# Global attention: products with the values in rows of three tiles, sums evicted one tile later

## The chip, the cores and the metric

One core of a Trainium2 chip runs the whole program. The metric is the device time of one execution in microseconds, lower is better. TensorE (PE) multiplies, VectorE (DVE), ScalarE (ACT) and GpSimd (POOL) work on its results, and SyncE (SP) issues the DMAs. Each engine works through its own queue in order; they meet only at semaphores.

## What is computed

The reference normalizes x (4 x 1024 x 256), and adds to it the output of a global causal attention of 16 heads and the output of a network of two layers with local attention. The change touches the global attention alone:

```python
q = q / math.sqrt(D)                       # B = 4, H = 16, T = 1024, D = 16
scores = jnp.einsum('bhqd,bhkd->bhqk', q, k)
scores = jnp.where(causal[None, None], scores, jnp.float32(-jnp.inf))
attn = jax.nn.softmax(scores, axis=-1)
out = jnp.einsum('bhqk,bhkd->bhqd', attn, v)
...
return x + attention + local_layers
```

## The kernel before

The program has four stages one after the other: `project` (layer norm and projections of all four batches), `attend` (the global attention), `local_layers` (both local layers) and `finish`. In `attend` the 64 pairs of batch and head are worked off two at a time, so there are 32 head pairs; the code calls one `(i, j)`, with j running over RING = 4 and i over 8 turns. Turns 1 to 6 are a loop on the chip, the first and the last are unrolled. The two heads of a pair lie on partitions 0 to 63 and 64 to 127 of `qs` and `ks`, and their matmuls run side by side on two halves of the array's rows.

Each pair is done twice, in nine tiles of 512 columns a head:

- The first pass (`scores` of TensorE, L691) makes queries by keys into `ps_s`, four banks, so two tiles. VectorE (`scores`, L863) takes the maximum of each query out of it. This pass runs two pairs ahead of the second one.
- The maxima, negated, are transposed by TensorE (`turn_maxima`, L719), copied twice by ScalarE (`keep_maxima`, L824), split by POOL and sent by DMA into two extra rows of `qs`.
- The second pass (`scores_t`, L731) makes keys by queries with the maximum already subtracted, into `ps_t`. ScalarE (`exp_tile`, L808) takes the exponential of it, one instruction of 128 x 512 for each head, into one of six `prob` buffers. POOL sets the upper triangle of the diagonal blocks to zero (`mask_diagonal`).
- `weighted` (L743) multiplies `prob` by the values `vs`, which carry a column of ones for the sums, into the one bank `ps_o`, on 32 columns of the array for each of four groups. All nine tiles of a pair accumulate there.
- ScalarE copies `ps_o` out (`keep_sums`, L817), TensorE transposes it (`turn_output`, L724), ScalarE copies that (`keep_turned`), VectorE inverts the sums and POOL multiplies.

`ps_t` has three banks and each tile takes two of them in turn; `free_banks` (L704) makes TensorE wait until the last user of a bank has been read. For tile n that is the first exponential of tile n - 1; for tile 3 it is the copy of the maxima, which also go through `ps_t`, and for tile 5 the second exponential of tile 4. `weighted(0)` waits for `sums_ready` of the pair before, as it begins a new sum in `ps_o`. `exp_tile` waits until the values' product of six tiles ago is done.

The order of TensorE's queue is written out by hand in its `step` (L769): for each of the nine n it does scores_t(n) of this pair, scores(n) of the pair two further on, and weighted of the tile LAG = 2 before, which for n = 0 and 1 belongs to the pair before. The maxima follow at n = 2 and the output's transpose at n = 4. ScalarE's `step` (L840) has keep_sums behind the exponentials of n = 1, keep_maxima behind n = 2, keep_turned behind n = 4.

Of the kernel before, what the change touches and what calls it, by code (L numbers as in the profile page):

```python
# [115 lines left out]
def is_zero(n):  # L116

    return isinstance(n, int) and n == 0
# [294 lines left out]
TILES2 = len(SECOND_PASS)  # L413
MASKED = [0, 2, 4, 7, 8]
COLUMN_TILES = ((0, 3, 4, 7), (1, 2, 5, 6))
LAG = 2
HEADS2 = HC // 2
TWOS = UNITS // 2
RING = 4
TURNS = TWOS // RING  # L420
# [34 lines left out]
def columns_of(kt, a, c):  # L455


    tiles = [t for t in COLUMN_TILES[c] if on_diagonal(t, a) and t >= kt]
    return tiles, 2 * a + (tiles[0] != COLUMN_TILES[c][2 * a]) if tiles else 0


def number(i, j):

    return RING * i + j
# [13 lines left out]
def bank_of(kind, n=0, h=0):  # L478

    return units(kind, n)[h] % 3  # L480
# [42 lines left out]
def attend(nc, ctx, tensor, psum, sem, w_qkv, w_o, w_raw, weights_in, q_parts, k_parts, neg_max, attn_out,  # L523
# [42 lines left out]
    def is_last(i, j, n=1):  # L566
        return isinstance(i, int) and number(i, j) >= TWOS - n

    def is_start(i, j, n=1):
        return isinstance(i, int) and number(i, j) < n  # L570

    def shifted(i, j, n):
        return i + (j + n) // RING, (j + n) % RING
# [4 lines left out]
    def buffer_of(j, n):  # L578
        return prob[(TILES2 * j + n) % BUFFERS]

    with nc.Block() as block:
# [61 lines left out]
        def _(sp):  # L643
# [13 lines left out]
            def store_tile(b, n):  # L657

                sp.wait_ge(out_done, HEADS2 * (b + 1))
                sp.dma_start(attn_out[bass.ds(KT * b + COLUMN_TILES[n % 2][n // 2], 1)].rearrange("c p e -> p c e"),  # L660
# [29 lines left out]
        def _(pe):  # L690
            def scores(i, j, k):  # L691


                count = TILES2 * number(i, j) + k
                if not isinstance(count, int) or count >= 2:
                    pe.wait_ge(bank_used, 2 * (count - 1))
                for (t, _), k0, n, at in FIRST_PASS[k]:
                    for h in range(2):
                        r = slice(64 * h, 64 * h + ROWS)
                        mm = pe.matmul(ps_s[:, score_bank(j, k, h), at:at + n], qs[j][r, t * P:(t + 1) * P], ks[j][r, k0:k0 + n],  # L700
                                       start=True, stop=True)
                mm.then_inc(s_made, 1)
# [28 lines left out]
            def scores_t(i, j, n):  # L731

                free_banks(i, j, "tile", n)
                if n == 0:
                    pe.wait_ge(max_loaded[j], 32 * (i + 1))
                for (kt, _), lo, cols, at in SECOND_PASS[n]:
                    for h in range(2):
                        r = slice(64 * h, 64 * h + ROWS + 2)
                        mm = pe.matmul(ps_t[:, bank_of("tile", n, h), at:at + cols], ks[j][r, kt * P:(kt + 1) * P], qs[j][r, lo:lo + cols],  # L739
                                       start=True, stop=True)  # L740
                mm.then_inc(st_made, 1)

            def weighted(i, j, n):  # L743

                u = number(i, j)
                if n == 0:
                    pe.wait_ge(v_ready, u + 1)
                    if not is_zero(u):
                        pe.wait_ge(sums_ready, u)
                if n in MASKED:  # L750
                    pe.wait_ge(masked, len(MASKED) * u + MASKED.index(n) + 1)
                else:
                    pe.wait_ge(p_ready, 2 * (TILES2 * u + n + 1))
                for (kt, a), lo, cols, at in SECOND_PASS[n]:
                    for c in range(2):
                        tiles, place = columns_of(kt, a, c)
                        if not tiles:
                            continue
                        first, step_ = at + tiles[0] * P - lo, (tiles[-1] - tiles[0]) * P
                        for h in range(2):  # L760
                            g = 2 * c + h
                            held = buffer_of(j, n)[:, h, first:first + step_ + P]
                            if step_ > P:
                                held = held.rearrange("p (t n) -> p t n", n=P)[:, ::step_ // P, :]
                            mm = pe.matmul(ps_o[g * VW:(g + 1) * VW, place * P:(place + len(tiles)) * P], vs[j][:, h, kt, :],  # L765
                                           held, start=(kt, a) == (0, 0), stop=(kt, a) == ((7, 1), (5, 1))[c])
                mm.then_inc(pv_done, 1)

            def step(i, j):  # L769
                if not is_last(i, j, 2):  # L770
                    ia, ja = shifted(i, j, 2)
                    pe.wait_ge(loaded[ja], LOADS * (ia + 1))
                for n in range(TILES2):
                    scores_t(i, j, n)
                    if not is_last(i, j, 2):
                        scores(*shifted(i, j, 2), n)
                    if n >= LAG:
                        weighted(i, j, n - LAG)
                    elif not is_start(i, j):
                        weighted(*shifted(i, j, -1), TILES2 + n - LAG)  # L780
                    if n == 2 and not is_last(i, j):
                        free_banks(i, j, "maxima")
                        turn_maxima(*shifted(i, j, 1))
                    if n == 4 and not is_start(i, j):
                        free_banks(i, j, "output")
                        turn_output(*shifted(i, j, -1))
# [7 lines left out]
            for j in range(RING):  # L794
                step(0, j)
# [2 lines left out]
                    step(i, j)  # L798
            for j in range(RING):
                step(TURNS - 1, j)  # L800
            for n in range(LAG):
                weighted(TURNS - 1, RING - 1, TILES2 + n - LAG)
            pe.wait_ge(p_ready, 2 * TILES2 * TWOS)
            turn_output(TURNS - 1, RING - 1)

        @block.scalar
        def _(act):
            def exp_tile(i, j, n):  # L808

                count = TILES2 * number(i, j) + n  # L810
                act.wait_ge(st_made, count + 1)
                if not isinstance(count, int) or count >= BUFFERS:
                    act.wait_ge(pv_done, count - BUFFERS + 1)
                for h in range(2):
                    act.activation(buffer_of(j, n)[:, h], ps_t[:, bank_of("tile", n, h)], ACT.Exp).then_inc(p_ready, 1)  # L815

            def keep_sums(i, j):  # L817
                u = number(i, j)
                act.wait_ge(pv_done, TILES2 * (u + 1))
                if not is_start(i, j, 2):  # L820
                    act.wait_ge(out_turned, u - 1)
                act.activation(sums[j % 2][:], ps_o[:], ACT.Copy).then_inc(sums_ready, 1)  # L822

            def keep_maxima(i, j):  # L824

                u = number(i, j)
                act.wait_ge(max_turned, u + 1)
                if not is_zero(i):
                    act.wait_ge(max_stored[j], 16 * i)
                act.activation(max_rows[j][:], ps_t[0:2 * KT, bank_of("maxima"), 0:P], ACT.Copy)  # L830
                act.activation(max_parts[j][:, HI, :], ps_t[0:2 * KT, bank_of("maxima"), 0:P], ACT.Copy).then_inc(max_hi, 1)  # L831

            def keep_turned(i, j):
                u = number(i, j)
                act.wait_ge(out_turned, u + 1)
                if not is_start(i, j, 2):
                    act.wait_ge(out_done, u - 1)
                act.activation(turned[j % 2][:].rearrange("p t h w -> p (t h w)"), ps_t[:, bank_of("output"), :], ACT.Copy).then_inc(turned_kept, 1)

            def step(i, j):  # L840
                for n in range(TILES2):
                    exp_tile(i, j, n)
                    if n == LAG - 1 and not is_start(i, j):
                        keep_sums(*shifted(i, j, -1))
                    if n == 2 and not is_last(i, j):
                        keep_maxima(*shifted(i, j, 1))
                    if n == 4 and not is_start(i, j):
                        keep_turned(*shifted(i, j, -1))

            keep_maxima(0, 0)  # L850
            for j in range(RING):
                step(0, j)
            with act.Fori(1, TURNS - 1) as i:
                for j in range(RING):
                    step(i, j)
            for j in range(RING):
                step(TURNS - 1, j)
            keep_sums(TURNS - 1, RING - 1)
            keep_turned(TURNS - 1, RING - 1)
# [1075 lines left out]
```

## Time and profile before

| | us |
|---|---|
| median of 3 runs | 2045.23 |
| lowest and highest | 2038.64, 2062.5 |
| profiled execution | 2053.15 |
| its span, first to last instruction | 2051.4 |
| TensorE busy in the span | 1802.6 (88%) |
| VectorE busy | 1481.5 (72%) |
| ScalarE busy | 1199.7 (58%) |
| POOL busy | 858.2 (42%) |
| granted clock of TensorE, mean | 0.945 |

The shares are averages over four stages; what the change is worth is read from its own stage. Times in the profile are microseconds from the first instruction, unless marked ns. A clock of 1 is the full 2.4 GHz. Ends of matmuls are modelled, starts are recorded. "L739" is line 739 of the kernel: there scores_t is made, at L700 the first-pass scores, at L765 the products with the values, at L815 the exponentials, at L822 the copy of the sums.

### The profile page before, as it was taken

The numbers are of one execution on the slowest core, as the hardware profiler recorded it, in microseconds if no ns is written. First come the engines' busy times: TensorE is split into PE (matmuls) and PEld (weight loads), VectorE is DVE, ScalarE is ACT, GpSimd is POOL, SyncE is SP. The second block draws the span as 40 slices with busy tenths as digits, with TensorE's granted clock in tenths as the row PEclk, the third lists the DMA queues.
The fourth block names the chain that finished last, engine by engine and source line by source line (L and its number), as shares of the span: only waits on it lengthen the run. The fifth ranks groups of instructions, "written<-read, shape, count | busy, mean of one in ns | idle before, by whom it ended". The sixth has DMA issues, their size and how long they took to land. (4 is left out here: it accounts for less than half of the span.)

```text
span 2051.4 us, 44735 instructions
## 1 busy us (share of the span) xinstructions
PE 1802.6 (88%) x14144; PEld 1365.1 (67%) x14144; DVE 1481.5 (72%) x4494; ACT 1199.7 (58%) x2749; POOL 858.2 (42%) x862
## 2 busy tenths in 40 slices
PE   6669999999966999999978999599999999699976
PEld 5544444444425888888856888478888887588865
DVE  6457999999927999999964444499999997544423
ACT  3215888888865777777753333277777777333321
POOL 1001333333324555555524444355555554244432
PEclk9776999999988999999998999799999999899989
DMA  4752222333212101111013221201111110122128
GB/s 164 234 181 72 66 68 63 69 74 73 61 54 75 30 27 32 33 32 32 27 36 104 62 62 31 79 27 32 32 30 30 30 32 22 58 62 62 51 83 266
DMA packets 129388, 136.33 MB, mean 66 GB/s; under 512 B 13844, under 2 KB 112936, under 8 KB 129080
## 3 DMA queue, kind: packets, MB, share of 16 engines
q1 hardware_dynamic: 129208, 134.11, 22.4%
q8 instruction: 91, 1.49, 0.3%
q14 instruction: 89, 0.73, 0.1%
HBM read 87.32 MB, written 46.68 MB: 65 GB/s over the span
## 5 line engine op out<-in xcount | busy, mean ns | idle before, releaser
L815 ACT ACTIVATE prob<-ps_t 128x512 f32<-128x512 f32 x576 | 313.3, 598 | 77.2 <-PE ps_t L739 71.9
L1076 POOL TENSOR_TENSOR plain<-plain 128x512 f32<-128x512 f32 x128 | 164.3, 1284 | 381.2 <-DVE plain L1596 381.2
L1450 ACT ACTIVATE plain<-plain 128x256 f32<-128x256 f32 x512 | 254.8, 499 | 68.4 <-DVE plain L1609 66.0
L876 DVE CUSTOM_DVE_ANT_0 ps_s<-ps_s,causal 128x512 f32<-128x512 f32 (+3 forms) x512 | 235.1, 521 | 16.0 <-PE ps_s L700 9.6
L597 POOL TENSOR_SCALAR_AFFINE_SELECT prob<-prob 128x256 f32<-128x256 f32 x256 | 100.0, 409 | 305.9 <-ACT prob L815 305.8
L405 PE MATMUL l_ps_k<-wqkv_s,rounded 128*128 128x512 f32 x768 | 214.8, 415 | 11.6 <-DVE rounded L1568 11.6
L1619 DVE TENSOR_SCALAR plain<-plain 128x256 f32<-128x256 f32 x512 | 206.8, 446 | 9.1
L765 PE MATMUL ps_o<-prob,vs 128*32 128x256 f32 (+1 forms) x2816 | 192.8, 364 | 7.2 <-ACT sums L822 4.8
L1078 POOL TENSOR_TENSOR plain<-plain,l_minus_half 128x16 f32<-128x16 f32 x64 | 186.7, 2918 | 7.0
L882 DVE TENSOR_REDUCE minus_far<-ps_s 128x1 f32<-128x512 f32 x256 | 164.4, 685 | 28.3 <-PE ps_s L700 25.5
L1290 PE MATMUL l_ps_s<-ident,plain 128*128 128x128 f32 x1024 | 152.9, 283 | 34.0 <-DVE plain L1619 33.7
L405 PEld LDWEIGHTS l_ps_k<-wqkv_s,rounded 128*128 128x128 f32 x768 | 136.8, 191 | 56.2 <-issue 27.3
L739 PE MATMUL ps_t<-qs,ks 50*128 50x512 f32 (+3 forms) x768 | 149.3, 427 | 18.8 <-ACT max_parts L831 16.9
L1290 PEld LDWEIGHTS l_ps_s<-ident,plain 128*128 128x128 f32 x1024 | 114.7, 142 | 73.8 <-issue 41.8
L1460 ACT ACTIVATE plain<-l_ps_s 128x512 f32<-128x512 f32 x256 | 146.5, 598 | 7.6 <-PE l_ps_s L1290 3.9
L700 PE MATMUL ps_s<-ks,qs 48*128 48x512 f32 (+3 forms) x768 | 134.2, 389 | 18.2 <-PEq L161 8.6
L1368 PE MATMUL l_ps_s<-w_s,rounded 128*128 128x256 f32 x1088 | 141.3, 287 | 9.0 <-POOL rounded L1106 9.0
L739 PEld LDWEIGHTS ps_t<-qs,ks 50*128 50x128 f32 x768 | 67.1, 192 | 116.3 <-ACT prob L815 87.2
L1368 PEld LDWEIGHTS l_ps_s<-w_s,rounded 128*128 128x128 f32 x1088 | 133.1, 191 | 15.2 <-POOL rounded L1106 12.2
L1084 POOL TENSOR_TENSOR plain<-plain 128x512 f32<-128x512 f32 x128 | 131.3, 1048 | 8.5
L1106 POOL TENSOR_TENSOR rounded<-plain,rounded 128x512 fp32r<-128x512 f32 x80 | 102.3, 1287 | 72.1 <-ACT rounded L1504 72.1
L1279 PE MATMUL l_ps_s<-plain 64*128 64x256 f32 x1024 | 127.8, 389 | 2.4 <-ACT plain L1435 2.4
(145 smaller groups left out, 3695.9 us busy)
## 6 DMA issues: line engine op xcount, KB each, us to landing
q_parts<-shared SPq DMA_DIRECT2D x32, 256.0 KB
k_parts<-shared SPq DMA_DIRECT2D x32, 256.0 KB
qs<-q_parts SPq DMA_DIRECT2D x64, 128.0 KB, 2.9
ks<-k_parts SPq DMA_DIRECT2D x64, 128.0 KB, 3.1
plain<-layer_in SPq DMA_DIRECT2D x128, 64.0 KB, 1.9
plain<-layer_in SPq DMA_DIRECT2D x64, 128.0 KB, 2.2
layer_mid<-plain SPq DMA_DIRECT2D x64, 128.0 KB, 1.7
plain<-layer_mid SPq DMA_DIRECT2D x32, 256.0 KB, 5.0
```

The lines of the kernel that those rows point to most:

```text
L405: mm = pe.matmul(out, stationary(a, f), moving(b, f), start=n == 0, stop=n == len(steps) - 1)
L739: mm = pe.matmul(ps_t[:, bank_of("tile", n, h), at:at + cols], ks[j][r, kt * P:(kt + 1) * P], qs[j][r, lo:lo + cols], start=True, stop=True)
L765: mm = pe.matmul(ps_o[g * VW:(g + 1) * VW, place * P:(place + len(tiles)) * P], vs[j][:, h, kt, :], held, start=(kt, a) == (0, 0), stop=(k ...
L815: act.activation(buffer_of(j, n)[:, h], ps_t[:, bank_of("tile", n, h)], ACT.Exp).then_inc(p_ready, 1)
L876: ins = dve.tensor_tensor_reduce(made, made, causal[:, CHUNK - n:CHUNK], -1.0, -NEG, ALU.add, ALU.min, minus_max[half][:, h, t:t + 1])
L882: dve.tensor_reduce(minus_far[half][:, h, t - CT:t - CT + 1], ps_s[:, banks[h], :], AX.X, ALU.max, negate=True).then_inc(bank_used, 1)
L1076: pool.tensor_tensor(straight[:, s], straight[:, s], crossed[:, s], ALU.add).then_inc(added, 1)
L1078: pool.tensor_tensor(rnorm, norm2, minus_half[:], ALU.pow).then_inc(r_ready, 1)
L1290: mm = pe.transpose(turned_bank(p)[:, (2 * h2 + s) * P:(2 * h2 + s + 1) * P], prob[p][:, h2, s * P:(s + 1) * P], ident[:])
L1368: mm = pe.matmul(ps_out[:, q // 2, (q % 2) * E:(q % 2 + 1) * E], hid[:, a, f, q * P:(q + 1) * P], w2_s[:, b, f, :], start=f == 0 and n == ...
L1450: ins = act.activation(prob[p][:, h2, :], prob[p][:, h2, :], ACT.Exp, bias=minus_max[:, h:h + 1], scale=-1.0, accum_out=row_sum[:, h:h + 1])
L1619: ins = dve.tensor_scalar(prob[p][:, h2, :], prob[p][:, h2, :], row_inv[:, h:h + 1], None, ALU.mult)
```

## The change

TensorE no longer does one tile of values in each step. It does three one after the other at n = 1, 4 and 7: at n = 1 tiles 6, 7 and 8 of the pair before, at n = 4 tiles 0, 1 and 2, at n = 7 tiles 3, 4 and 5. The steps between have scores_t and scores alone. At the very end the last three tiles remain instead of two. ScalarE's keep_sums is moved from behind the exponentials of n = 1 to behind keep_maxima at n = 2.

```diff
@@ -414,6 +414,7 @@
 MASKED = [0, 2, 4, 7, 8]
 COLUMN_TILES = ((0, 3, 4, 7), (1, 2, 5, 6))
 LAG = 2
+IN_A_ROW = 3
 HEADS2 = HC // 2
 TWOS = UNITS // 2
 RING = 4
@@ -774,10 +775,13 @@
                     scores_t(i, j, n)
                     if not is_last(i, j, 2):
                         scores(*shifted(i, j, 2), n)
-                    if n >= LAG:
-                        weighted(i, j, n - LAG)
-                    elif not is_start(i, j):
-                        weighted(*shifted(i, j, -1), TILES2 + n - LAG)
+                    if (n - LAG + 1) % IN_A_ROW == 0:
+                        first = n - LAG + 1 - IN_A_ROW
+                        for m in range(first, first + IN_A_ROW):
+                            if m >= 0:
+                                weighted(i, j, m)
+                            elif not is_start(i, j):
+                                weighted(*shifted(i, j, -1), TILES2 + m)
                     if n == 2 and not is_last(i, j):
                         free_banks(i, j, "maxima")
                         turn_maxima(*shifted(i, j, 1))
@@ -798,8 +802,8 @@
                     step(i, j)
             for j in range(RING):
                 step(TURNS - 1, j)
-            for n in range(LAG):
-                weighted(TURNS - 1, RING - 1, TILES2 + n - LAG)
+            for n in range(IN_A_ROW):
+                weighted(TURNS - 1, RING - 1, TILES2 + n - IN_A_ROW)
             pe.wait_ge(p_ready, 2 * TILES2 * TWOS)
             turn_output(TURNS - 1, RING - 1)
 
@@ -840,10 +844,10 @@
             def step(i, j):
                 for n in range(TILES2):
                     exp_tile(i, j, n)
-                    if n == LAG - 1 and not is_start(i, j):
-                        keep_sums(*shifted(i, j, -1))
                     if n == 2 and not is_last(i, j):
                         keep_maxima(*shifted(i, j, 1))
+                    if n == 2 and not is_start(i, j):
+                        keep_sums(*shifted(i, j, -1))
                     if n == 4 and not is_start(i, j):
                         keep_turned(*shifted(i, j, -1))
```

## Rows read from the trace of the kernel before

**Rows 1.** The page: the span, and the group of the exponentials.

```profile
span 2051.4 us, 44735 instructions
...
L815 ACT ACTIVATE prob<-ps_t 128x512 f32<-128x512 f32 x576 | 313.3, 598 | 77.2 <-PE ps_t L739 71.9
```

**Rows 2.** Windows: length, busy us of PE, PEld, DVE, ACT, POOL; clock; DMA.

```profile
160.00:203.00 43.00, 40.98 (x314) 19.30 (x313) 31.91 (x105) 25.90 (x52) 10.03 (x25) 0.63 0.18 39
...
346.00:560.00 214.00, 201.17 (x2236) 102.06 (x2232) 200.06 (x662) 175.01 (x349) 69.97 (x173) 0.98 0.31 71
...
573.40:597.40 24.00, 20.50 (x237) 8.98 (x232) 2.44 (x9) 21.37 (x42) 7.36 (x18) 1.00 0.05 14
```

**Rows 3.** Waits, 200 to 560 us: total us, times, longest.

```profile
PEld ps_t L739 <- ACT prob L815: 69.6, 202, 0.8
PEld ps_o L765 <- issue: 67.1, 217, 0.6
```

**Rows 4.** Timeline of TensorE, one pair: start, length, what [idle before].

```profile
508.06 0.50 PE L739 MATMUL ps_t<-qs,ks 50*128 50x512 f32 x2
...
509.33 0.51 PE L739 MATMUL ps_t<-qs,ks 50*128 50x512 f32 x2
...
510.05 0.64 PE L765 MATMUL ps_o<-prob,vs 128*32 128x128 f32 x12
510.62 0.50 PE L739 MATMUL ps_t<-qs,ks 50*128 50x384 f32 x4
...
511.77 0.64 PE L765 MATMUL ps_o<-prob,vs 128*32 128x256 f32 x8 [0.29 <-ACT sums L822]
512.34 0.28 PE L721 MATMUL ps_t<-ident,minus_max 128*16 128x128 f32 x1
513.13 0.50 PE L739 MATMUL ps_t<-qs,ks 50*128 50x512 f32 x2 [0.51 <-ACT max_parts L831]
...
514.41 0.50 PE L739 MATMUL ps_t<-qs,ks 50*128 50x256 f32 x4
...
515.07 0.64 PE L765 MATMUL ps_o<-prob,vs 128*32 128x128 f32 x12
515.64 0.66 PE L728 MATMUL ps_t<-ident,sums 128*128 128x128 f32 x4
516.23 0.50 PE L739 MATMUL ps_t<-qs,ks 50*128 50x512 f32 x2
...
517.47 0.50 PE L739 MATMUL ps_t<-qs,ks 50*128 50x512 f32 x2
...
520.01 0.50 PE L739 MATMUL ps_t<-qs,ks 50*128 50x384 f32 x4
...
521.30 0.50 PE L739 MATMUL ps_t<-qs,ks 50*128 50x512 f32 x2
```

**Rows 5.** Timeline of ScalarE in the same pair.

```profile
508.68 1.09 ACT L815 ACTIVATE prob<-ps_t 128x512 f32<-128x512 f32 x2 [0.28 <-PE ps_t L739]
...
512.83 0.25 ACT L831 ACTIVATE max_parts<-ps_t 16x128 fp32r<-16x128 f32 x1
```

**Rows 6.** Timeline at the end of the attention, the last pair.

```profile
595.73 0.50 PE L739 MATMUL ps_t<-qs,ks 50*128 50x512 f32 x2
...
596.92 0.51 PE L739 MATMUL ps_t<-qs,ks 50*128 50x384 f32 x4
...
597.36 1.27 PE L765 MATMUL ps_o<-prob,vs 128*32 128x256 f32 x16
```

**Rows 7.** Lines by form, 200 to 560 us: count | busy us, mean ns | idle before.

```profile
L765 PE MATMUL ps_o<-prob,vs 128*32 128x256 f32 x1492 | 138.7, 398 | 5.1 <-ACT sums L822 4.8 <-issue 0.2
```

**Rows 8.** Timeline of TensorE in the first pair, at the lower clock.

```profile
161.37 0.63 PE L739 MATMUL ps_t<-qs,ks 50*128 50x512 f32 x2
...
162.78 0.71 PE L739 MATMUL ps_t<-qs,ks 50*128 50x384 f32 x4
...
164.26 1.08 PE L765 MATMUL ps_o<-prob,vs 128*32 128x256 f32 x8
```

## The prediction

> **What bounds the kernel now.** I read the page first, for the span, then the busy time in windows to find the stretch that the change touches, then the waits in it, and then the timeline of one head pair, of TensorE and of ScalarE. The span is 2051.4 us [rows 1]. The global attention lies at about 160 to 600 us, 32 head pairs of nine tiles. In its main part (346 to 560 us) TensorE is busy 201.2 of 214 us, 94%, VectorE 93% and ScalarE 82% [rows 2], so no engine has much room, and yet none of them is simply the limit. The waits say why: TensorE's loads for the transposed scores waited 202 times for ScalarE's exponentials [rows 3], and ScalarE in turn for the transposed scores. That is a ring, and the code explains it: `ps_t` has three banks and a tile takes two, so scores_t(n+1) must wait for the first exponential of tile n (`free_banks`), and that exponential waits for scores_t(n). Only one tile can be in flight.
>
> The ring can be timed. In [rows 4] scores_t of tile 0 starts at 508.06, its exponentials start at 508.68 [rows 5], 0.62 us later; the first lasts 0.60 the line of L815 in [rows 1], and scores_t of tile 1 starts at 509.33, 0.05 us after that. 0.62 + 0.60 + 0.05 = 1.27 us from tile to tile. Near the end, where TensorE has no first-pass scores left to make, two tiles are 1.19 us apart at 595.73 and 596.92 [rows 6]: the same ring with the shorter start, with TensorE idle in it. So a tile takes 1.19 to 1.27 us **however little TensorE does between two scores_t**. TensorE's own row of scores_t, scores and one tile of values takes 1.25 to 1.29 (520.01 to 521.30 is the last step): it fits into the ring nearly exactly. The two limits coincide, which the change is to be judged by.
>
> One pair, start of scores_t to start of the next, from [rows 4] (T0 = 508.06, next T0 = 521.30): tile 0 1.27, tile 1 1.29, tile 2 2.51, tile 3 1.28, tile 4 1.82, tile 5 1.24, tiles 6 and 7 2.54, tile 8 1.29; together 13.24 us. Tile 2 is long because weighted(0) waits for `sums` (0.29 idle at 511.77) and then the maxima go PE, ScalarE, PE; tile 4 because of the turned output.
>
> **The change, part by part.** No instruction is added or taken away; all DMAs and all queues but TensorE's and ScalarE's keep their order. Per pair TensorE gets three heavy steps (n = 1, 4, 7), with three tiles of values behind scores, and six light ones without any.
>
> *A light step.* Its work of scores_t and scores ends before the ring is round, so TensorE waits and the step costs the ring: 1.27 for tiles 0 and 3, 1.19 for tiles 6 and 8 (before 1.25 to 1.29), 1.24 for tile 5, whose exponentials come behind the copy of the turned output as now. TensorE's time saved there, 0.57 per tile of values, is not gained, as nothing else can be issued: its queue is in order and stands at the bank wait.
>
> *A heavy step.* scores_t, scores, then the row. The values started 0.72 us after scores_t at n = 1 (509.33 to 510.05) and 0.66 at n = 4 (514.41 to 515.07) [rows 4]. One tile of values alone costs 0.57 (515.07 to 515.64). In a row: eight matmuls are two sets of four side by side, the whole is 0.64 long and one is 0.40 [rows 4, 7], so the second set starts 0.24 after the first, and a following tile about 0.50 after its forerunner. Row of three: 0.50 + 0.53 + 0.57 = 1.60 us. Bounds: below, 2 x 0.48 + 0.57 = 1.53; above, the only two tiles in a row in the trace, at the very end, where 16 matmuls took 1.27 and eight take 0.64, so 0.63 apart [rows 6], though there the second also waited for its mask: 2 x 0.63 + 0.57 = 1.83. I take 1.60, nearer the lower end, as the masks will have been ready long before. Meanwhile the two exponentials of tile n are done 0.62 + 1.09 = 1.71 us after scores_t [rows 5] and ScalarE has nothing more: scores_t(n+1) stands behind the row. So the heavy step costs TensorE's work in full: n = 1 0.72 + 1.60 = 2.32; n = 7 the same; n = 4 0.66 + 1.60 + 0.59 (four transposes of the sums, 515.64 to 516.23) = 2.85.
>
> The other side of it: the weights of the values are loaded only when the scores are through, before them the load unit stood idle 217 times, 67.1 us, with no releaser [rows 3], 0.31 us each. The Trainium skill (TensorEngine Tiling (Array Packing), Key Properties) says that a change of tiling mode drains TensorE; the trace agrees, with those 0.31 us. By that rule alone fewer changes of mode would be a gain, which is the rival on the other side below. My sum has what of it lies on the path: 3 x 0.57 - 1.60 = 0.11 us a row.
>
> *The sums, one tile later.* keep_sums moves from behind exp(1) to behind keep_maxima at n = 2, and weighted(0), which waits for it, from n = 2 to n = 4. The wait of 0.29 us and the tile of values before the maxima's transpose go away. Step 2 is then: exponentials start 0.58 after scores_t (between 0.54 and 0.62), take 1.09, then the two copies of the maxima, at most 0.46 (transpose ends 512.34 + 0.28 = 512.62, copies end 512.83 + 0.25 = 513.08 [rows 4, 5]), and 0.05 to scores_t(3): 2.18 us instead of 2.51, a gain of 0.33. keep_sums itself (0.60, as an exponential) now runs while scores_t(3) does (0.62 until the next exponential), so it is hidden; without that cover it would cost 0.6 a pair. The values of tiles 6 to 8 that it waits for end a whole step earlier.
>
> *Other waits.* exp(6) needs weighted(0): issued at n = 4, done. The masks of POOL (busy 33% [rows 2]) are asked for at least two steps after the exponentials, as now. VectorE needs 0.93 x 13.24 = 12.4 us a pair, and will have more than that. PE's first-pass scores come in uneven steps, but `ps_s` holds two tiles of them. These I price at nothing; the first of them would be late only if a heavy step grew by another 1 us.
>
> **The sum.** 1.27 + 2.32 + 2.18 + 1.27 + 2.85 + 1.24 + 1.19 + 2.32 + 1.19 = 15.83 us a pair, 2.59 more than 13.24: three heavy steps +3.09, tile 2 -0.33, the light steps -0.17. Pair 0 has no row at n = 1, the others do; the last two pairs, without scores, lose about 2.4 by the same reckoning. 31 x 2.59 = **80 us more**. The profiled execution took 2053.15 us (its span 2051.4 and 1.75 around it), 7.9 above the median of the runs, 2045.23; so 2053 + 80 = 2133 for a profiled execution and 2045.2 + 80 = **2125 us** for the median.
>
> Bounds of it: rows of 1.53 (-0.21 a pair), tiles 0 and 3 at 1.19 (-0.16), step 2 at 2.10 (-0.08) give +2.1 a pair, +66, 2111. Rows of 1.83 (+0.69) give +3.3, +102, 2147.
>
> **The rivals.**
> *Likeliest, 0.70: the ring starves behind each row.* 2125, own range 2105 to 2150.
> *The clock, 0.12.* TensorE would be busy about 12.5 of 15.8 us, 79%. In the last two pairs it was busy 85% and the granted clock stayed 1.00; at 160 to 203 us the clock was 0.63 of full, most of it at the lower level of 1.2 GHz, though the engine was busy 95% [rows 2]. At that level light steps take 1.41 (161.37 to 162.78) and the way to the values 1.48 (162.78 to 164.26) [rows 8], a row about 2.8 (one tile of values 1.08, in a row somewhat less), so a pair 5 x 1.41 + 2.9 (tile 2) + 2 x 4.28 + 5.2 (tile 4) = 23.7, 7.9 more than at 2.4 GHz. If some five pairs more run at it: +40, 2165. The Trainium skill (TensorE: Matmul & The Clock Gate, A second HAM failure mode: psum-queue depth-cycling) describes small idles of TensorE between groups at which the clock goes to and fro; that would be this case, and the last two pairs speak against it.
> *ScalarE catches up, 0.08.* Two exponentials take 1.09 us; if the light steps after a heavy one could run at ScalarE's own pace of about 1.0, five of them would give back 0.2 each: +1.6 a pair, +50, 2095. Against it: the ring's 1.19 is there in [rows 6] with TensorE idle.
> *The changes of mode decide, 0.05, the other side.* If TensorE were the limit and the ring had slack, the six changes of mode per three tiles become two, four times about 0.1 saved (0.57 for a tile alone less 0.48 in a row), 1.2 a pair, and 0.3 at tile 2; VectorE's 12.4 us a pair then bounds it: -0.8 a pair, -25, **2020 us**. It decides only if scores_t(n+1) could start less than about 1.0 us after scores_t(n) in a light step, that is, without the exponential between; the third bank would have to be free already. The waits of [rows 3] speak against slack.
> *Nothing to see, 0.05.* Gain and loss cancel, which needs a row's surplus to be under 0.2 us where I have 1.03: 2045.
>
> **How the numbers follow.** Slower by over 1%: 0.70 + 0.12 + 0.08 = 0.90; within 1% 0.05; faster 0.05 (1% is about what a measurement of this kernel can tell from no change). The range 2092 to 2165 takes in the bounds of the rows, the catching up, five pairs at the lower clock and the scatter of the runs (2038 to 2062).
>
> **What the profile after would show.** The steps of scores_t of one pair: near 2.3 at n = 1 and 7, 2.85 at n = 4, 2.2 at n = 2, and 1.2 to 1.27 elsewhere. ScalarE idle for over 1 us before the exponentials of tiles 2 and 8, put down to PE ps_t (71.9 us in all now [rows 1], then over 130), and before the copy of the turned output. TensorE idle about 0.5 us before each scores_t behind a light step. No wait for `sums` at L765. Busy times of all engines as before, the span longer by 80, all of it between 160 and 690 us. The prediction is wrong if a row takes under 1 us (then TensorE's turning round was dearer than I read), if the light steps fall under 1.1 us, or if the granted clock in this stretch is under 0.95 for long.

## The result, and the profile after

The changed kernel takes 2179.47 us (median of 4 runs, 2166.33 to 2187.43) against 2041.93 before (4 runs): ratio 1.0607, 95% interval 1.0553 to 1.0661. It is slower by 6%, where 4% was forecast; 2179 lies above the range of 2092 to 2165. Ratios in this document leave out executions that took over 1.5% longer than the fastest of the same kernel.

The page after, the span, the busy time of the engines and the group of the exponentials (L819 now):

```profile
span 2185.7 us, 44741 instructions
...
PE 1853.8 (85%) x14144; PEld 1418.2 (65%) x14144; DVE 1488.7 (68%) x4494; ACT 1199.0 (55%) x2749; POOL 857.2 (39%) x862
...
L819 ACT ACTIVATE prob<-ps_t 128x512 f32<-128x512 f32 x576 | 312.6, 595 | 157.8 <-PE ps_t L740 148.8
```

The span is 134 us longer, with as many matmuls, exponentials and reductions as before. ScalarE's wait for the transposed scores has doubled, from 71.9 us in [rows 1] to 148.8. From the first scores_t to the last the attention takes 567.6 us instead of 437.1, 130.5 of the 134.

Now one pair, TensorE's timeline, in a place where the clock stayed up (start, length, [idle before]). It answers to [rows 4]:

```profile
561.33 0.50 PE L740 MATMUL ps_t<-qs,ks 50*128 50x512 f32 x2 [0.41 <-ACT prob L819]
...
562.60 0.50 PE L740 MATMUL ps_t<-qs,ks 50*128 50x512 f32 x2 [0.53 <-ACT prob L819]
562.94 0.46 PE L701 MATMUL ps_s<-ks,qs 48*128 48x128 f32 x4
563.32 1.50 PE L766 MATMUL ps_o<-prob,vs 128*32 128x256 f32 x28
564.75 0.50 PE L740 MATMUL ps_t<-qs,ks 50*128 50x384 f32 x4
...
566.80 0.49 PE L740 MATMUL ps_t<-qs,ks 50*128 50x512 f32 x2 [1.06 <-ACT max_parts L835]
...
568.07 0.50 PE L740 MATMUL ps_t<-qs,ks 50*128 50x256 f32 x4 [0.53 <-ACT prob L819]
...
568.74 1.50 PE L766 MATMUL ps_o<-prob,vs 128*32 128x256 f32 x28
570.17 0.66 PE L729 MATMUL ps_t<-ident,sums 128*128 128x128 f32 x4
570.76 0.50 PE L740 MATMUL ps_t<-qs,ks 50*128 50x512 f32 x2
```

Each light step but n = 2 ends with TensorE idle 0.4 to 0.5 us, waiting for an exponential, and is 1.19 to 1.27 long; step 2 ends with 1.06 us idle, waiting for the copies of the maxima. The row at n = 1 keeps the next scores_t until 564.75, 2.15 us after the one before. On the other side of the ring ScalarE, in the same pair, is idle 1.07 us before the exponentials of tile 2 and 1.08 before the turned output:

```profile
563.22 1.08 ACT L819 ACTIVATE prob<-ps_t 128x512 f32<-128x512 f32 x2 [0.18 <-PE ps_t L740]
565.37 1.09 ACT L819 ACTIVATE prob<-ps_t 128x512 f32<-128x512 f32 x2 [1.07 <-PE ps_t L740]
...
570.86 0.60 ACT L842 ACTIVATE turned<-ps_t 128x512 f32<-128x512 f32 x1 [1.08 <-PE ps_t L729]
```

All steps of the attention can be read in this way. The table has the medians of the steps, start of scores_t to start of the next, that lay wholly at the full clock (in pairs 2 to 29), and of those wholly at the lower one. The last column is the sum of the nine:

| step n | 0 | 1 | 2 | 3 | 4 | 5 | 6 | 7 | 8 | pair |
|---|---|---|---|---|---|---|---|---|---|---|
| before | 1.27 | 1.29 | 2.52 | 1.27 | 1.82 | 1.24 | 1.24 | 1.29 | 1.29 | 13.23 |
| forecast | 1.27 | 2.32 | 2.18 | 1.27 | 2.85 | 1.24 | 1.19 | 2.32 | 1.19 | 15.83 |
| after | 1.27 | 2.15 | 2.05 | 1.27 | 2.69 | 1.24 | 1.19 | 2.16 | 1.20 | 15.22 |
| after, 1.2 GHz | 1.55 | 3.97 | 2.33 | 1.49 | 4.91 | 1.49 | 1.49 | 3.97 | 1.49 | 22.69 |

At the full clock the change costs 15.22 - 13.23 = 1.99 us a pair, 31 x 1.99 = 62 us. That is not half of 130.5. The rest is the clock. Windows of the attention's main part after (busy us of PE, PEld, DVE, ACT, POOL; clock), and below them nine windows that are the nine steps of one pair:

```profile
346.00:560.00 214.00, 175.08 (x1678) 98.51 (x1676) 152.29 (x496) 130.58 (x260) 52.01 (x129) 0.81 0.22 52
```

```profile
484.04:485.31 1.27, 0.73 (x4) 0.31 (x5) 1.24 (x5) 1.09 (x3) 0.66 (x2) 1.00 0.45 155
485.31:487.46 2.15, 2.15 (x34) 1.38 (x34) 2.15 (x8) 1.53 (x3) 0.51 (x2) 1.00 0.68 185
487.46:489.51 2.05, 0.99 (x11) 0.56 (x7) 2.01 (x7) 1.43 (x5) 0.18 (x1) 1.00 0.82 158
489.51:490.78 1.27, 0.73 (x5) 0.30 (x6) 0.55 (x2) 1.08 (x3) 0.99 (x3) 1.00 0.00 0
490.78:495.06 4.28, 4.28 (x40) 2.54 (x40) 2.43 (x10) 1.52 (x3) 1.11 (x3) 0.60 0.03 8
495.06:496.31 1.25, 0.74 (x6) 0.30 (x6) 0.47 (x1) 1.14 (x3) 0.00 (x0) 1.00 0.00 0
...
497.50:501.23 3.73, 3.73 (x38) 2.01 (x39) 2.89 (x13) 1.52 (x3) 0.99 (x2) 0.54 0.00 0
501.23:502.42 1.19, 0.79 (x10) 0.47 (x6) 0.21 (x1) 0.65 (x2) 0.00 (x0) 1.00 0.00 0
```

The mean granted clock is 0.81 where it was 0.98 [rows 2], and it goes to and fro between the full 2.4 GHz and 1.2 GHz within a pair: after the light steps 2 and 3 it is down in step 4, where the row is then 4.28 long instead of 2.69, and down again in step 7. Between pair 3 and pair 29 the trace has 37 falls. 5 of them lie in step 1, 20 in steps 3 and 4, 12 in step 7, so behind light steps or at the end of one; all 37 rises lie within a heavy step or the one behind it. In all, 213 us of the attention lie at 1.2 GHz, 46 before. So the loss comes in two parts, 62 us of the order and about 68 of the clock.

### The profile page after: what moved, and what is told of

It is laid out like the page before. It is cut to its first block and busy times, and to the rows that moved or that the text cites. A ratio compares the mean times of both kernels' runs of the same rounds, so it can differ in the third digit from the quotient of the medians.

```text
span 2185.7 us, 44741 instructions
## 1 busy us (share of the span) xinstructions
PE 1853.8 (85%) x14144; PEld 1418.2 (65%) x14144; DVE 1488.7 (68%) x4494; ACT 1199.0 (55%) x2749; POOL 857.2 (39%) x862
## 3 DMA queue, kind: packets, MB, share of 16 engines
q8 instruction: 91, 1.49, 0.3%
## 5 line engine op out<-in xcount | busy, mean ns | idle before, releaser
L819 ACT ACTIVATE prob<-ps_t 128x512 f32<-128x512 f32 x576 | 312.6, 595 | 157.8 <-PE ps_t L740 148.8
L740 PE MATMUL ps_t<-qs,ks 50*128 50x512 f32 (+3 forms) x768 | 160.7, 459 | 105.8 <-ACT prob L819 73.5
L740 PEld LDWEIGHTS ps_t<-qs,ks 50*128 50x128 f32 x768 | 73.6, 211 | 216.4 <-ACT prob L819 136.4
L766 PE MATMUL ps_o<-prob,vs 128*32 128x256 f32 (+1 forms) x2816 | 204.1, 447 | 0.8 <-POOL prob L598 0.8
L701 PE MATMUL ps_s<-ks,qs 48*128 48x512 f32 (+3 forms) x768 | 142.3, 411 | 16.3 <-PEq L161 8.2
L766 PEld LDWEIGHTS ps_o<-prob,vs 128*32 128x32 f32 x2816 | 108.4, 137 | 70.6 <-issue 45.8
```

## The experiments

My theory after the result: the rows starve the ring and cost 62 us; the idle time of TensorE in the light steps lets the clock fall and costs the other half; the sums' move on its own is a gain. Rivals: the dense rows themselves bring the clock down; the clock goes by something other than idle time. Ratios below are to the kernel before, measured beside each on the same chip.

**The change again**, beside two of the others:

> The changed kernel itself, beside the others on the same chip. Theory: 1.06 times before, as in the first measurement; granted clock in 210 to 700 us about 0.84.

2177.98 us, ratio 1.0615 (1.0576 to 1.0654); clock 0.82 in 210 to 580 us, a pair at full clock 15.22. The result repeats, and so does the clock's pattern: 44 falls between pairs 3 and 29, again all in steps 1, 3, 4 and 7, and 211 us of the attention at 1.2 GHz.

**Is it the idle time? The light steps filled.** The first-pass scores of light steps are made twice, the same matmuls into the same banks:

```diff
-                        scores(*shifted(i, j, 2), n)
+                        scores(*shifted(i, j, 2), n, times=1 if (n - LAG + 1) % IN_A_ROW == 0 else 2)
```

> The changed kernel with the first-pass scores of each light step made twice (the same matmuls into the same banks, the output stays the same), so that TensorE idles 0.15 us there instead of 0.5. Theory (the idle of the light steps lets the clock fall, and that is half of the loss): the granted clock of the stretch 210 to 700 us goes back to 0.95 or more, the light steps stay at 1.19 to 1.27 and the rows at 2.16, a pair 15.2: before + 62, about 2105, faster than the changed kernel by 70 though TensorE does more. Rival (the dense rows bring the clock down, or it is the load): clock 0.84 or lower, and 2180 or more, since at the lower clock a light step then takes longer.

2133.94 us, ratio 1.0402 (1.0338 to 1.0465). More work for TensorE, and some 45 us less than the changed kernel. The light steps stayed at 1.20 to 1.27 and a pair at full clock at 15.22: these added matmuls cost a light step nothing, since the ring is the limit there. That part of the theory stands. The clock rose only to 0.94 instead of the 0.95 or more expected, and 2134 is not 2105. All 17 falls that were left between pairs 3 and 29 lay in steps 3 and 4, behind the long wait for the maxima at n = 2. So that gap was filled too:

```diff
-                        scores(*shifted(i, j, 2), n, times=1 if (n - LAG + 1) % IN_A_ROW == 0 else 2)
+                        scores(*shifted(i, j, 2), n, times=1 if (n - LAG + 1) % IN_A_ROW == 0 else 3 if n == 2 else 2)
```

> As the filled kernel, with the scores of n = 2 made three times, where TensorE stood idle longest, waiting for the copies of the maxima. Theory (it is idles, and those left at n = 2 and 3 let the clock fall in step 4): granted clock in the stage 0.98 or more, few falls at n = 4, steps at full clock unchanged, 15.2 a pair: before + 62 to 68, 20 us less than the filled kernel. Rival (the row with the four transposes at n = 4 brings it down): the falls stay at n = 4, the time within 5 us of the filled kernel.

2109.39 us, ratio 1.0298 (1.0272 to 1.0325), 61 us above before. The same stretch, step 2 to step 5 of one pair, TensorE:

```profile
503.18 0.50 PE L740 MATMUL ps_t<-qs,ks 50*128 50x384 f32 x4
503.52 0.92 PE L701 MATMUL ps_s<-ks,qs 48*128 48x512 f32 x6
504.37 0.28 PE L722 MATMUL ps_t<-ident,minus_max 128*16 128x128 f32 x1
505.23 0.50 PE L740 MATMUL ps_t<-qs,ks 50*128 50x512 f32 x2 [0.58 <-ACT max_parts L835]
505.57 0.64 PE L701 MATMUL ps_s<-ks,qs 48*128 48x512 f32 x4
506.50 0.51 PE L740 MATMUL ps_t<-qs,ks 50*128 50x256 f32 x4 [0.29 <-ACT prob L819]
```

The idle before scores_t(3) is 0.58 instead of 1.06, the one before scores_t(4) 0.29 instead of 0.53, and the steps are as long as without the added matmuls, 2.05 and 1.27. The granted clock in the stage and the time of each kernel, from windows of 210 to 580 us of before, the change, filled, filled more:

```profile
210.00:580.00 370.00, 347.17 (x3866) 175.33 (x3858) 343.47 (x1141) 304.57 (x607) 123.85 (x304) 0.98 0.29 66
```

```profile
210.00:580.00 370.00, 301.24 (x2956) 170.12 (x2956) 269.48 (x878) 231.18 (x459) 93.86 (x231) 0.83 0.22 52
```

```profile
210.00:580.00 370.00, 322.01 (x3509) 189.24 (x3507) 292.51 (x961) 251.78 (x503) 101.97 (x251) 0.94 0.25 57
```

```profile
210.00:580.00 370.00, 324.85 (x3742) 193.81 (x3732) 308.55 (x1015) 264.94 (x528) 107.53 (x264) 0.99 0.26 61
```

At 0.99 the time spent at the lower clock in the attention is 44 us, that of before (46), and what is left of the loss is 61 us, which is the 62 of the order. The two halves are separated: the row order costs 62 us at an equal clock, and 68 us more through the clock. The rival at n = 4 fell: the row with the four transposes is the same in this kernel, and the falls went from 17 to 2. Matmuls whose results nobody needed took half of the loss away. They shorten TensorE's idle time and add to its work at once, so these two runs do not say which of the two the clock goes by.

**Rows of two.**

```diff
-IN_A_ROW = 3
+ROWS_OF = {1: (-2, -1), 4: (0, 1), 6: (2, 3), 8: (4, 5), 0: (-3,)}
...
-                    if (n - LAG + 1) % IN_A_ROW == 0:
-                        first = n - LAG + 1 - IN_A_ROW
-                        for m in range(first, first + IN_A_ROW):
-                            if m >= 0:
-                                weighted(i, j, m)
-                            elif not is_start(i, j):
-                                weighted(*shifted(i, j, -1), TILES2 + m)
+                    for m in ROWS_OF.get(n, ()):
+                        if m >= 0:
+                            weighted(i, j, m)
+                        elif not is_start(i, j):
+                            weighted(*shifted(i, j, -1), TILES2 + m)
...
```

> Rows of two tiles of values at n = 1, 4, 6 and 8, the ninth tile alone at n = 0, sums as in the change. Theory (a heavy step costs TensorE's work in full, light ones the ring): at full clock n = 1 1.72, n = 2 2.05, n = 4 2.25, n = 6 1.66, n = 8 1.72, the rest 1.19 to 1.27, a pair 14.4, +35 us and what the clock adds (between before's 0.98 and the change's 0.84): 2075 to 2115. Rival (a row of two still fits into what the ring leaves): within 1% of before.

2110.43 us, ratio 1.0260 (1.0192 to 1.0328). The steps at full clock were 1.72, 2.05, 2.26, 1.67 and 1.72 for n = 1, 2, 4, 6 and 8, a pair 14.39: forecast 14.4. The order's part is 31 x (14.39 - 13.23) = 36 us; the clock was 0.91 in 210 to 580 us, which adds the rest. A row of two is already more than the ring leaves.

**The sums' move alone.** One tile of values a step as before, three behind instead of two, and the maxima's transpose ahead of them:

```diff
-LAG = 2
+LAG = 3
...
-                    if n >= LAG:
-                        weighted(i, j, n - LAG)
-                    elif not is_start(i, j):
-                        weighted(*shifted(i, j, -1), TILES2 + n - LAG)
                     if n == 2 and not is_last(i, j):
                         free_banks(i, j, "maxima")
                         turn_maxima(*shifted(i, j, 1))
+                    if n >= LAG:
+                        weighted(i, j, n - LAG)
+                    elif not is_start(i, j):
+                        weighted(*shifted(i, j, -1), TILES2 + n - LAG)
...
-                    if n == LAG - 1 and not is_start(i, j):
-                        keep_sums(*shifted(i, j, -1))
                     if n == 2 and not is_last(i, j):
                         keep_maxima(*shifted(i, j, 1))
+                    if n == 2 and not is_start(i, j):
+                        keep_sums(*shifted(i, j, -1))
```

> Only the second part of the change: values one tile a step, three tiles behind instead of two, the maxima's transpose ahead of them at n = 2, keep_sums behind keep_maxima. Theory (the sums' move is a gain and the rows are the loss): step 2 falls from 2.51 us to about 2.05, as in the changed kernel at full clock, all other steps stay, the clock stays at 0.98 in the stage: a pair 12.8 instead of 13.24, so 13 to 15 us faster than before, about 2028. Rival (the step is bound by something that the sums hid, or VectorE's 12.4 us a pair holds it): no change, within 5 us of before.

2031.46 us, ratio 0.9891 (0.9844 to 0.9938): faster than before. Step 2 of one pair, TensorE and then ScalarE:

```profile
453.09 0.50 PE L739 MATMUL ps_t<-qs,ks 50*128 50x384 f32 x4
453.50 0.50 PE L700 MATMUL ps_s<-ks,qs 48*128 48x512 f32 x2
453.93 0.28 PE L721 MATMUL ps_t<-ident,minus_max 128*16 128x128 f32 x1
454.14 0.64 PE L765 MATMUL ps_o<-prob,vs 128*32 128x128 f32 x12
455.14 0.50 PE L739 MATMUL ps_t<-qs,ks 50*128 50x512 f32 x2 [0.36 <-ACT max_parts L831]
```

```profile
454.83 0.25 ACT L831 ACTIVATE max_parts<-ps_t 16x128 fp32r<-16x128 f32 x1
454.99 0.57 ACT L822 ACTIVATE sums<-ps_o 128x512 f32<-128x512 f32 x1
455.76 1.08 ACT L815 ACTIVATE prob<-ps_t 128x512 f32<-128x512 f32 x2 [0.19 <-PE ps_t L739]
```

Step 2 is 2.05 us instead of 2.52, and the copy of the sums (454.99 to 455.56) lies in the time in which ScalarE would wait for scores_t(3) in any case. A pair is 12.78, still above the 12.4 us that VectorE needs. By the steps that is 31 x (13.23 - 12.78) = 14 us, and 19 were measured. The clock has the rest, some 4 x 1.6 us: before's trace has four falls after pair 3, in pairs 12, 16, 20 and 24, behind the wait at n = 2, and each of these pairs took 14.8 us instead of 13.2; this one has none between pairs 3 and 29. This is the good half of the change, and the fastest order that was tried.

With the transpose left behind the values, otherwise the same:

> One tile a step, three behind, keep_sums late, but the maxima's transpose stays behind the values at n = 2. Theory (the gain is that nothing waits for the sums; the transpose ends before ScalarE is through with exp(2) anyway, 0.69 + 0.57 + 0.28 = 1.54 against 1.64 us after scores_t): step 2 2.05 to 2.1, time as with the transpose ahead, 1% under before. Rival (the transpose ahead of the values made the gain): step 2 2.3 or more.

2034.84 us, ratio 0.9927 (0.9895 to 0.9960). Step 2 was 2.20, between the two values that I had set: most of the gain is the sums', 0.15 us of it the transpose's place. The transpose started 1.39 us after scores_t, but the copies of the maxima began 1.70 us after it, where they began 1.59 after it with the transpose ahead. My sum of 1.54 against 1.64 left no slack for the way from one engine to the other.

**The rows without the sums' move.**

```diff
+                    if n == LAG - 1 and not is_start(i, j):
+                        keep_sums(*shifted(i, j, -1))
                     if n == 2 and not is_last(i, j):
                         keep_maxima(*shifted(i, j, 1))
-                    if n == 2 and not is_start(i, j):
-                        keep_sums(*shifted(i, j, -1))
```

> The changed kernel with keep_sums back behind the exponentials of n = 1, so the rows alone. Theory (the rows hide most of what the old place of keep_sums cost, as weighted(0) is at n = 4 anyway): ScalarE waits for the row at n = 1 and copies the sums while scores_t(2) runs, step 2 grows by about 0.1 from 2.05 us, a pair 15.3, and the time is within 1% of the changed kernel, some 3 us more. Rival (the two gains and losses just add: keep_sums late is worth the 0.47 us that it brought with one tile a step): step 2 about 2.5, 15 us more than the changed kernel.

2189.15 us, ratio 1.0690 (1.0649 to 1.0731), 11 us or 0.5% above the change beside it. Step 2 was 2.06, not 2.5, and a pair 15.23: with the rows, the place of keep_sums hardly matters, because weighted(0) stands at n = 4 in both. So the two parts of the change do not add up: what the sums' move is worth alone, 0.47 us a pair, the rows give by themselves. The profiled executions of the two differ by 1.3 us; the 11 us between the medians are not explained by the steps; the mean clocks of the executions, 0.903 to 0.913 against 0.910 to 0.919, go with them.

**Idle time without rows.** To see whether the rows have a part in the clock's falls, the kernel before with two thirds of the values' products left out:

```diff
+                if n not in (0, 1, 8):
+                    pe.wait_ge(pv_done, TILES2 * u + n)
+                    pe.sem_inc(pv_done, 1)
+                    return
                 for (kt, a), lo, cols, at in SECOND_PASS[n]:
```

> The kernel before with the products of tiles 2 to 7 left out (their semaphore is still raised; the attention's output lacks them), so six of nine steps are light and no two tiles of values stand in a row. Theory (idles of TensorE of some 0.5 us a step bring the clock down): granted clock 0.9 or less in the stage, and no gain or a loss, 2040 to 2075, though a third of TensorE's work is gone. Rival (the rows bring it down): clock stays at 0.98 or more and the steps keep to the ring, 1.19 to 1.27: a pair about 12.9, 2030. Both: no step under 1.15 us.

2162.55 us, ratio 1.0532 (1.0468 to 1.0596). With less work the kernel is 112 us slower, and the clock was at 1.2 GHz from the first step of the attention to the last (light steps 1.49). It needs no row for that. As it was down when the attention began, this run shows a clock that did not rise, and not one that fell. It also went further than I had expected, so I filled this kernel too:

```diff
-                        scores(*shifted(i, j, 2), n)
+                        scores(*shifted(i, j, 2), n, times=1 if 1 <= n <= 3 else 2)
```

> The kernel before with the products of tiles 2 to 7 left out, as in the run with idles and no rows (2162 us, granted clock 0.50 through the whole stage), but the first-pass scores made twice in the six light steps. Theory (idles of TensorE keep the clock down, not the missing of the values' products, which are the only matmuls on all 128 rows): the clock rises within the first pairs, stays at 0.95 or more, the light steps go from 1.49 to 1.19 or 1.27 us, and the time is near 2035, 125 less than without the added matmuls. Rival (the values' products are what the clock goes by): clock 0.50 as before, light steps 1.9 or more, 2250 or above.

2172.94 us, ratio 1.0560 (1.0468 to 1.0651). Here my theory, as I had put it, fell. The windows of 210 to 580 us of the two, unfilled and filled:

```profile
210.00:580.00 370.00, 332.44 (x1733) 171.39 (x1737) 277.36 (x900) 243.08 (x471) 95.89 (x235) 0.50 0.23 55
```

```profile
210.00:580.00 370.00, 355.75 (x2037) 206.17 (x2035) 270.73 (x883) 238.35 (x463) 94.45 (x231) 0.52 0.23 52
```

TensorE is busy 96% of the time and the clock stays down, but for four spells of 7 to 10 us. A matmul takes longer at the lower clock (eight of the values' 1.08 us in [rows 8], 0.64 in [rows 4]), so busy shares can be set against each other only at the same clock. The kernel before has such a stretch, at the start of the attention:

```profile
160.00:192.00 32.00, 30.54 (x200) 14.30 (x196) 21.95 (x71) 16.64 (x33) 6.38 (x17) 0.50 0.12 28
```

There TensorE was busy 95%, with a tile of values in every step, and the clock rose at its end and stayed up for 143 us. The rival did not fit either (light steps 1.39 to 1.72, not 1.9, as the ring hides most of the added matmuls at this clock too). Idle time as the profile counts it does not decide alone: with products in every step the clock came up, with scores in their place it did not at the same busy share. (The values' products are not the only matmuls on all 128 rows, as the expectation has it: the transposes of the sums and of the maxima are too, `128*128` and `128*16` in the profile, and they ran in all kernels.)

Can scores at least hold a clock that is up? All products in the first four pairs, then the kernel above:

```diff
-                if n not in (0, 1, 8):
+                if n not in (0, 1, 8) and not is_start(i, j, RING):
...
-                        scores(*shifted(i, j, 2), n, times=1 if 1 <= n <= 3 else 2)
+                        scores(*shifted(i, j, 2), n, times=1 if 1 <= n <= 3 or is_start(i, j, RING) else 2)
```

> As the filled kernel without most products (2173 us, clock 0.52), but the first four head pairs are as in the kernel before, with all products and no added scores; from the fifth pair on the products of tiles 2 to 7 are left out and the scores of six steps made twice (the attention's output lacks those products). If scores alone hold a clock once it is up: it rises near 205 us as before and stays at 0.95 or more, 2035 to 2050. If the products are needed to hold it as well: it falls within a few pairs of the fifth and is mostly at 0.5 from there, 2140 us or more.

2151.95 us (2 runs), ratio 1.0495 (1.0326 to 1.0663). Windows between the changes of the clock, and pairs 5 to 7 alone:

```profile
214.00:286.00 72.00, 63.55 (x596) 33.55 (x596) 68.47 (x228) 60.84 (x120) 24.16 (x61) 1.00 0.26 61
286.00:398.00 112.00, 108.67 (x618) 63.04 (x616) 82.11 (x269) 71.88 (x139) 27.75 (x68) 0.50 0.26 56
```

```profile
245.20:285.10 39.90, 34.08 (x293) 18.18 (x293) 38.37 (x129) 33.70 (x67) 13.70 (x34) 1.00 0.27 64
```

The clock rose at 214 us, in pair 2, while all products were made, held through four pairs without most of them (4 to 7, 13.0 to 13.4 us each, the pace of before), fell at 286 in pair 8 and stayed down for 112 us. So the state lasts for some time either way: pairs of the same instructions took 13.3 us or 17.8, by what the clock was. In pairs 5 to 7 TensorE was busy 85%, at the full clock. The kernel filled more, at 0.99, was busy 88% (324.85 of 370), so at the full clock these runs do not tell a lower busy share from missing products. Neither of the two expectations is quite it; the second is nearer.

**Half the matmuls, the same time.** Products of tiles 2 to 7 for one head of two, whose matmuls run side by side:

```diff
-                        for h in range(2):
+                        for h in range(2 if n in (0, 1, 8) else 1):
```

> The kernel before with the products of tiles 2 to 7 made for one head of the two (the attention's output lacks the other head's part): the two heads' matmuls run side by side, so a tile of values should take TensorE nearly as long as before, 0.57 us, with the same idles, but half the matmuls. The idle theory: granted clock 0.98 and before's time within 1%. Rival, which the last run brought up (scores alone, with TensorE busy 96%, did not raise the clock; it rose only where products with the values ran): the clock goes by how much of the array's work is done and not by idle time, and falls here to 0.9 or less for long, 2080 us or more.

The ratio is 1.0018 (0.9975 to 1.0062), that of the idle theory; the medians of all executions are 2059.45 and 2050.31. But the ten executions reach from 2039.53 to 2097.69 us, and the profiled one, the slowest, has pairs of 13.2 us at the full clock and others of 21.7 wholly at the lower one; 168 us of its attention lie at 1.2 GHz. So pairs of the same instructions run at either clock, here within one execution. The kernel before scatters too, from 2037.71 to 2080.51 beside it, the mean clock going with the time (0.954 and 0.928), so it is not shown that leaving out half the matmuls made the clock less steady. I leave it as undecided.

**The entry.** The first pair starts at 1.2 GHz in every kernel, as in [rows 8]. In the kernel with the late sums, the first-pass scores ahead of the first pair were made twice:

```diff
                 for k in range(TILES2):
-                    scores(0, j, k)
+                    scores(0, j, k, times=2)
```

> The kernel with the sums late and one tile a step, with the first-pass scores of the first two pairs made twice, where TensorE is busy 58% at the lower clock and waits for VectorE. If idles alone kept the clock down there, it would rise some 30 us earlier and save up to 15 us of the first pairs: 0.982 of before. If scores do not raise the clock, as the filled kernel without products showed, no change against the same kernel unfilled: 0.989 of before.

2033.47 us, ratio 0.9897 (0.9848 to 0.9945), the same as unfilled, 0.9891. In the one profiled execution the clock rose 18 us earlier after the first instruction (172 instead of 190 us), but the mean clock of its other runs, 0.947 to 0.951, is no higher than in the unfilled kernel, 0.948 to 0.954. No gain shows.

## Why the prediction was wrong

The direction and one of the two mechanisms, the ring that starves behind a row, were right. The other, the clock, was left out of the sum, and with it the size was wrong: 80 us forecast, 137 measured. By its steps:

- *The ring of 1.19 to 1.27 us:* right. Light steps were 1.19, 1.20, 1.24 and 1.27 at the full clock, and half as much work again of TensorE in them (the filled kernel) did not move them.
- *ScalarE runs dry behind a row:* right, idle over 1 us before the exponentials of tiles 2 and 8 and before the turned output; 148.8 us in all, "over 130" was said.
- *The row of 1.60 us:* this term was mis-sized. It took 1.43 (563.32 to 564.75). I had 0.24 from a first set of four to the second, and from that 0.50 from tile to tile; a next tile follows after (1.43 - 0.57) / 2 = 0.43 and not 0.50. I had put 1.53 as the lower bound, so it lies outside what I allowed. Per pair 3 x 0.16 less. The Trainium skill (TensorEngine Tiling (Array Packing), Key Properties) says that changing the tiling mode drains the array; the row agrees, with 0.57 us for a tile alone and 0.43 within a row, 0.14 more for the tile that stands between other matmuls.
- *Step 2 at 2.18:* a little too dear, 2.05; the copies of the maxima followed the exponentials more closely. Together the order costs 62 us and not 80, so here I was too high.
- *The clock:* the step that failed. I gave it 0.12 and priced five pairs at the lower clock. It cost 68 us over the whole stage, with 213 us at 1.2 GHz. My ground for leaving it out was that the last two pairs of before stood at 1.00 although TensorE was busy only 85% [rows 2]. That compared busy shares. But those pairs had a tile of values in every step, and the runs show that the busy share does not tell the clock: at the lower clock it rose with TensorE 95% busy in the kernel before and stayed down at 96% with few products. They were also only 24 us long: the kernel that dropped most products after four pairs kept the full clock for 53 us, 85% busy, before it fell. Neither had I seen that a fall would come just in front of the heaviest step, where it costs 4.28 - 2.69 = 1.6 us. The price at the lower clock, 23.7 us a pair, was near the measured 22.7, in part by luck: light steps took 1.49 where I had 1.41, heavy ones 3.97 where I had 4.28. The Trainium skill (TensorE: Matmul & The Clock Gate, A second HAM failure mode: psum-queue depth-cycling) describes a clock that goes to and fro when TensorE, cycling through the banks of PSUM, stops briefly and often between groups of matmuls; the changed kernel's trace agrees, with 37 falls, and I had weighed it too lightly. What exactly brings the clock down stays open: filling the idle steps brought it back in the changed kernel and not in the one with few products.
- *"The sums, one tile later", a gain of 0.33 a pair:* right in kind, and larger alone (0.47), but the rows would have brought it without the move.
- *ScalarE catching up, and the changes of mode deciding:* neither came; no step was under 1.19 us.

## What to carry to other kernels

Before grouping matmuls to save changes of the array's mode, time the ring between the engines: with one tile in flight, work between two of its steps is free up to the ring's time and costs in full beyond it, so a group costs what it has above the ring's time, and the light steps give nothing back. Look at where TensorE would come to stand idle, and price a stage at the lower clock also when the present trace shows it full: here it doubled the loss, and idle slots filled with repeated matmuls took it away again. And try the parts of a change one at a time: the sums' move alone is 1.1% faster than before, which the whole had hidden.

## What was not expected of the hardware

- In the changed kernel, pairs 3 to 29, the granted clock went between 1.2 and 2.4 GHz up to several times in a pair of 15 to 20 us. All 37 falls lie behind steps with scores alone or at the end of one, all 37 rises in or just behind rows of the values' products.
- With two thirds of the values' products left out, and scores made twice, TensorE was 96% busy and yet at 1.2 GHz for 525 of the attention's 556 us. Before, with products in every step, the clock rose out of a stretch at 1.2 GHz in which TensorE was 95% busy. Why is open; the run with half the products did not settle it.
- The instructions of a pair alone do not set its clock: where all products were made in the first four pairs, pairs 5 to 7 took 13.3 us at 2.4 GHz and pairs 8 to 13, with the same instructions, 17.8 us at 1.2.
- Taking work away made the kernel 112 us slower, and adding it to the changed kernel made it 69 us faster.
